# The masked key copies of an attention unit, all four on GpSimd

### What is the reference?

```python
for d in range(DEPTH):                                   # DEPTH = 4
    qkv = jnp.einsum('ble,fe->blf', x, Wqkv[d]) + bqkv[d]
    q = qkv[..., :E].reshape(B, L, HEADS, hd).transpose(0, 2, 1, 3)
    k = qkv[..., E:2 * E].reshape(B, L, HEADS, hd).transpose(0, 2, 1, 3)
    logits = jnp.einsum('bhqd,bhkd->bhqk', q, k) * inv_sqrt_hd
    A = jax.nn.softmax(logits, axis=-1).mean(axis=1)
    A = jnp.where(triu & (A != 0), -jnp.inf, A)
    W = jax.nn.softmax(A + pos[None], axis=-1)
    sa = jnp.einsum('bqk,bke->bqe', W, x)
    x = _ln(x + sa, g1[d], bt1[d])
    ...
```

### What does the change do?

ScalarE's `keys` segment goes, GpSimd's makes all four copies, the scores wait for GpSimd's signal alone, and the table gives GpSimd's segment a length of 2.8 us. The plan is worked out anew from that table, so the order of all engines' lists can differ. Ahead of the first `head` step of a unit VectorE gets a wait for the end of the steps of earlier units that read `A8` and write `U8`.

```diff
-    "keys": "act 1.3 | act.projk; pool 1.4 | act.projk",
-    "soft0": "pe .65 | act.projq act.keys pool.keys <act.soft3; dve .75 | pe.soft0; act 2.4 | dve.soft0 <dve.head1",
+    "keys": "pool 2.8 | act.projk",
+    "soft0": "pe .65 | act.projq pool.keys <act.soft3; dve .75 | pe.soft0; act 2.4 | dve.soft0 <dve.head1",
...
                 if seg == "keys":
                     for R in jobs(it, "projk", h, l, "k0", "k1"):
                         pool.wait_ge(R.drained, R.nth)
-                    for k in range(ACT_KEYS, HROWS):
+                    for k in range(HROWS):
                         i = pool.tensor_scalar(kX[h][:, :, k, :], kP[h][:], c_("rowmask")[:, k:k + 1], 1.0, ALU.mult,
                                                ALU.mult)
                     i.then_inc(kx_pool.sem, 1)
...
-                elif seg == "keys":
-                    for R in jobs(it, "projk", h, l, "k0", "k1"):
-                        act.wait_ge(R.drained, R.nth)
-                    for k in range(ACT_KEYS):
-                        act.activation(kX[h][:, :, k, :], kP[h][:], ACT.Copy, scale=c_("rowmask")[:, k:k + 1]
-                                       ).then_inc(kx_act.sem, 1)
...
             def heads(it, n, h, t):
                 g = (n * TILES + t) % XB
+                if t == 0:
+                    dve.wait_ge(u_in.sem, u_in.at(it, n, 0))
                 dve.wait_ge(p_mul.sem, p_mul.at(it, n, t + 1))
...
                     if t == 0:
-                        pe.wait_ge(kx_act.sem, kx_act.at(it, n))
                         pe.wait_ge(kx_pool.sem, kx_pool.at(it, n))
```

More of the change, by code:

```diff
@@ L42 @@
 HROWS = HEADS // 2
-ACT_KEYS = 2
 CONST = {}
@@ L486, in vit_kernel @@
         s_full = signal("s_full", TILES)
-        kx_act = signal("kx_act", ACT_KEYS)
         kx_pool = signal("kx_pool")
```

### Where does the old version spend its time?

One profiled execution on the slowest core, in us unless ns is written; L12 is line 12 of the kernel. 1 busy time (PEld: TensorE's weight loads), 2 busy tenths in 40 slices (PEclk: granted clock), 3 DMA queues, 4 the chain that ended last, 5 costly groups with the idle time before them and its releaser, 6 DMA issues.

```text
span 1255.2 us, 24000 instructions
## 1 busy us (share of the span) xinstructions
PE 1059.4 (84%) x7576; PEld 843.7 (67%) x7576; DVE 851.4 (68%) x3096; ACT 844.1 (67%) x3545; POOL 427.9 (34%) x403
## 2 busy tenths in 40 slices
PE   6999898887788787999999976687878797599998
PEld 5777776555666565878987854465656565477886
DVE  0376767878888888966554548777888787963221
ACT  0456586879899997656546276878899997543321
POOL 1122344435545554411122043335454544310000
PEclk9999998889999999999999987787999998796856
DMA  9743222100000000121111100000000000000000
GB/s 352 296 155 111 84 78 78 39 1 1 1 2 2 2 1 2 40 78 49 39 48 48 48 1 1 1 1 1 1 2 2 1 2 1 1 1 4 14 1 18
DMA packets 14003, 50.42 MB, mean 40 GB/s; under 512 B 1975, under 2 KB 8376, under 8 KB 9144
## 3 DMA queue, kind: packets, MB, share of 16 engines
q1 hardware_dynamic: 11960, 42.85, 9.6%
q10 hardware_dynamic: 1920, 6.05, 1.3%
HBM read 46.76 MB, written 2.13 MB: 39 GB/s over the span
## 4 chain that ended last, share of the span: by engine, by line
PE 45%; DVE 27%; ACT 21%; issue 4%; DMA 2%; POOL 1%; DVEq 0%; SPq 0%; ACTq 0%; POOLq 0%
ACT P L744 12%; PE ring L1341 8%; PE pp L1185 7%; DVE st L875 4%; DVE nn L1042 4%; PE ring L1329 3%; PE ring L1443 3%; DVE A L909 3%; PE ring L1432 3%; DVE nn L1050 3%; PE ring L1228 2%; DVE mx L935 2%; PE S L1245 2%; ACT hT L795 2%; PE ring L1421 2%
## 5 line engine op out<-in xcount | busy, mean ns | idle before, releaser
L744 ACT ACTIVATE P<-S,mx 128x65 f32<-128x65 f32 x1024 | 304.4, 323 | 54.6 <-DVE mx L935 53.6
L615 POOL TENSOR_TENSOR P<-P,sm 128x520 f32<-128x520 f32 x128 | 135.6, 1059 | 322.0 <-DVE sm L904 322.0
L744 ACT ACTIVATION_READ_ACCUMULATOR P<-S,mx 128x1 f32 x1024 | 219.8, 215 | 0.0
L1185 PE MATMUL pp<-wpm,pix 128*128 128x128 f32 x1152 | 154.4, 287 | 23.2 <-DMA pixr<-x_rest 13.3
L1341 PE MATMUL ring<-w2s,hT 128*128 128x128 f32 (+1 forms) x1280 | 165.2, 284 | 9.3 <-DVE LC L984 4.9
L1185 PEld LDWEIGHTS pp<-wpm,pix 128*128 128x128 f32 x1152 | 143.2, 199 | 35.9 <-issue 31.7
L1341 PEld LDWEIGHTS ring<-w2s,hT 128*128 128x128 f32 (+1 forms) x1280 | 147.9, 178 | 26.7 <-issue 17.1
L1329 PE MATMUL ring<-xT,w1s 128*128 128x264 f32 (+1 forms) x512 | 149.8, 420 | 7.1 <-ACT xT L677 2.2
L909 DVE TENSOR_REDUCE A<-P 128x65 f32<-128x520 f32 x128 | 137.6, 1075 | 13.8 <-POOL P L615 13.7
L1245 PE MATMUL S<-kX,qT 64*64 64x260 f32 x1024 | 91.0, 426 | 56.1 <-ACT P L744 47.0
L795 ACT ACTIVATE hT<-ring,vec 128x256 f32<-128x256 f32 (+1 forms) x256 | 109.2, 481 | 22.7 <-PE ring L1329 22.6
(11 more groups left out here) (163 smaller groups left out, 2120.1 us busy)
## 6 DMA issues: line engine op xcount, KB each, us to landing
pix<-x_main SPq DMA_DIRECT2D x32, 1152.0 KB, 5.0
out<-nn SPq DMA_DIRECT2D x16, 128.0 KB
row<-rows ACTq DMA_DIRECT2D x1, 1536.0 KB, 9.6
wpm<-wp_main SPq DMA_DIRECT2D x1, 1152.0 KB
w1s<-w ACTq DMA_DIRECT2D x1, 1024.0 KB, 15.5
w2s<-w ACTq DMA_DIRECT2D x1, 1024.0 KB, 19.4
ew1s<-ew ACTq DMA_DIRECT2D x1, 1024.0 KB, 25.2
ew2s<-ew ACTq DMA_DIRECT2D x1, 1024.0 KB, 25.8
```

The lines of the kernel that those rows point to most:

```text
L615: pool.tensor_tensor(P[g][:], P[g][:], sm[g][:].unsqueeze(2).broadcast_to([D, HEADS, SEQ]), ALU.mult).then_inc(p_mul.sem, 1)
L744: i = act.activation(P[g][:, k, :], S[:, k // 4, SEQ * (k % 4):SEQ * (k % 4 + 1)], ACT.Exp, bias=mx[g][:, k:k + 1], accum_out=sm[g][:, k:k ...
L1185: mm(pp[:, 0:D], pix[i][:, k, :], wpm[:, k, :], start=(k == 0), stop=False)
```

### What were the times without the change?

| what | value |
|---|---|
| time, median of three runs | 1257.93 us |
| time of the profiled execution / its span | 1256.99 us / 1255.2 us |
| busy: TensorE matmul | 1059.4 us (84% of the span) |
| busy: VectorE | 851.4 us (68%) |
| busy: ScalarE | 844.1 us (67%) |
| busy: GpSimd | 427.9 us (34%) |
| score matmuls `S<-kX,qT` (L1245), TensorE busy | 91.0 us |
| exponentials `P<-S,mx` (L744), ScalarE idle just before them | 54.6 us |

### What was predicted before the run?

No engine is full; a mixed chain (TensorE 45%, VectorE 27%, ScalarE 21%, GpSimd 1%) sets the end. 1258 - 15 + 12 gives about 1255, less 1 us for other streams moving up: 1254 us, range 1239 to 1272 us.

### Did it help?

Change in run time: +5.3%.

The changed kernel takes 1321.73 us (median of three runs, 1317.87 to 1322.13) against 1257.93 us: a ratio of 1.0532, with a 95% interval of 1.0435 to 1.0628. It is slower by 63.8 us, outside the predicted range.

A forecast was written before the change was run, and what follows sets the result against it.

The forecast's parts named there:

- the size given to the new order: Lists of all engines: the new lists shuffle the order, estimated at some ten us either way, left out of the sum.
- The latency term: First scores of a unit: four copies in a row start them 1.42 us later, 45 us over 32 units, about 12 counted.
- The forecast's way to slower: First scores late by the whole 1.42 us in all 32 units, only ScalarE's 15 us back: about 1288 us.
- The gain of 15 us from ScalarE: Attention stages: 47.0 us of copies leave ScalarE, 31% of its work is on the chain, so about 15 us gained.
- GpSimd has the room: Attention stages, 880 to 1075 us: GpSimd is busy for 98 of 195 us, so it can take 45.3 us of copies.

### Why was the prediction wrong?

**The main cause of the slower time is the new order of the work.** With the lists of the changed kernel but two copies on ScalarE and two on GpSimd, as before, the kernel took 1318.2 us against 1256.3 us: the lists alone cost 62 us, where the whole change cost 64. With the changed kernel's lists and copies made by halves, so that the first scores wait less, it took 1322.5 us, no different from the change itself. The costs do not add up: with the old lists the four copies on GpSimd alone cost 36 us (1292.0 us).

**The step that failed most was the size given to the new order.** The prediction left it out of its sum and put the shuffle of the lists at "some ten us either way", with no row behind the figure. It cost 62 us. The old order held a rhythm: at the end of the first round the gap from one unit's scores to the next unit's was 9.7 to 10.4 us, unit after unit. With the new lists it is 8 to 20 us, in nearly the same sequence whether the copies are split between two engines, whole or made by halves. Four streams share one set of `qT`, `kP`, `kX` and `S`, and with in-order lists a wait of one engine can become a wait of the others. The planner takes the segment that can start earliest, and what still follows a segment counts only to break ties. Small steps throw it: 0.2 us more in the table for ScalarE's pair, with the copies where they were (and the changed kernel's wait of VectorE), cost 3.4% (1301.6 us), and 0.05 us more for GpSimd's copies made the changed kernel 1362.4 us. Which single exchange of segments breaks the rhythm was not traced.

**The latency term was mis-sized too: 12 us forecast.** The prediction let the first scores of a unit start 1.42 us later, 45 us over 32 units, and counted 27% of it. With the old lists kept and four whole copies on GpSimd the kernel took 1292.0 us (1277.6 to 1297.4); with the copies made by halves, 1263.4 us (1258.1 to 1269.4). So there the part of the wait that halves take away is worth about 29 us. Nothing hid it: in the trace with whole copies the last copy came 3.80 us after the last piece of the keys on average, 2.10 us before the change, and the gaps at the end of the first round grew from some 10.1 to some 12.1 us in every unit. The prediction reasoned from a row in which the scores wait for a copy 12 times that in the other 20 of 32 units something else comes last. But that row counts only where the copies ended TensorE's idle time. In the traces the first score matmul came a median of 0.26 us after the last copy before the change, and 0.15 us after: the copies were last, or nearly last, in most units. The forecast's way to slower, 1288 us, had this mechanism (first scores late by the whole 1.42 us in all 32 units), and with the old lists the kernel came near it at 1292.0 us. That figure also held 15 us of gain from ScalarE, which no run shows, so the nearness is partly luck. In the changed kernel the term is hidden: the new lists wait 18.8 us for copies where the old ones wait 56.3 us, and taking most of that wait away brought nothing.

The Trainium skill, "Perfetto Trace Analysis", section "Optimizing Scalar/DVE Operations", advises, for ScalarE and VectorE where they are not saturated but cause bubbles on others, that "breaking up instructions may allow work to be completed sooner". With the old lists the times agree for GpSimd's copies (1292.0 to 1263.4 us). With the new lists nothing was gained (1321.7 and 1322.5 us), though TensorE's wait for the copies fell from 18.8 to 3.9 us.

**The gain of 15 us from ScalarE was not shown.** The prediction took ScalarE's 31% share on the chain of its 47.0 us of copies. With the old lists and halves, ScalarE is relieved (805.3 us busy against 844.1) and the kernel is still 0.6% slower than before. The scores wait 25.8 us for copies there, 17.3 us more than the 8.5 us before, so some gain may hide behind it: the first scores still start later, as the first halves of all four copies were done 2.79 us after the last piece of the keys on average, and the two pairs before the change after 2.10 us. So a share of the chain did not give the gain here.

**What was right.** The median copy costs about the same on either engine (734 and 706 ns), and GpSimd has the room: it is busy for 36% of the span after the change. Neither decided the time. The sums of medians, 47.0 us off ScalarE and 45.3 us onto GpSimd, differ a little from the busy time of these copies: 43.4 us on ScalarE before, and 99.5 us on GpSimd after in place of 49.6 us.

**The wait that the change puts ahead of VectorE's first `head` step** is no rival. It waits for VectorE's own earlier steps. In the changed kernel VectorE was idle for 29.6 us before the `head` operations, and 29.4 us of that ended with GpSimd's product. The wait is also in the kernel with the old lists and halves, which is 7 us above the kernel before.

**How the loss shows on TensorE.** The span grew by 65.1 us: 32.0 us of idle time, and 33.1 us more busy time for the same 7576 matmuls. The kernels with broken rhythm have the low clocks (0.863 to 0.889 in the profiled executions), those with the old lists and four copies the higher ones (0.897 and 0.914). The clock and the gaps move together, and no run separates them.

**VectorE's 29.6 us** have two parts. With the new lists it was busy for 867.0 us with two copies on GpSimd and 881.0 us with four, so about 14 us go with the copies and about 16 us with the lists. The operations that grew most have the same median as before, but more of their instances run long. Two of them, minimum/median/maximum ns, first in the kernel before and then in the changed one:

```profile
L888 DVE TENSOR_SCALAR r<-nn,mv,rs x64: 305/335/1466, 93.8 to 1108.3; 128x128 f32<-128x128 f32 x64
L996 DVE TENSOR_TENSOR U<-U,A x32: 428/428/430, 69.0 to 1086.6; 128x260 f32<-128x260 f32 x32
```

```profile
L880 DVE TENSOR_SCALAR r<-nn,mv,rs x64: 286/336/2146, 94.7 to 1171.0; 128x128 f32<-128x128 f32 x64
L990 DVE TENSOR_TENSOR U<-U,A x32: 428/430/1557, 68.8 to 1141.1; 128x260 f32<-128x260 f32 x32
```

Of the first, 3 instances before and 8 after took over 200 ns more than the median; of the second, none before and 14 after. Each of these 25 overlaps a GpSimd instruction in the trace and ends just after one: 0.08 to 0.09 us for the first operation, 0.27 to 0.29 us for the second. Beside 13 of those 14 a key copy was running. Both the lists and the copies count: of the second operation 2 instances ran long with the new lists and two copies on GpSimd, and none with the old lists and four. The Trainium skill, "SBUF — State Buffer", section "Who interferes with whom", says that VectorE and GpSimd share a pair of ports, that a VectorE `tensor_scalar` in a two-port mode contends with GpSimd, and an operation with two SBUF inputs with a GpSimd instruction that reads SBUF, and that whichever issues first holds the pair for the whole instruction while the other is blocked. These overlaps agree with it; which mode the `tensor_scalar` ran in is not shown, and no run here took the contention away by itself.

### What carries over to other kernels?

Where a greedy planner orders the work, a change of its table is two changes: the work moves, and every list is drawn anew. Test them apart, with the old lists on the new work and the new lists on the old work, before the engine assignment is judged; here the lists were worth 62 us, six times what was allowed for them. Where a buffer that all streams share is filled by several instructions in a row, try to signal its first half early: with the old lists that took 29 us off, with the new ones nothing.

### What did the runs show of the hardware?

A GpSimd copy of half the size is not half as long: 483 ns median at 128x260 against 706 ns at 128x520, so making four copies in eight pieces costs 32 us more of GpSimd over the kernel. A VectorE instruction that runs beside a GpSimd instruction can last until that one has ended: a `tensor_scalar` with a median of 336 ns took 2146 ns, until 0.09 us after the second of two GpSimd instructions beside it. And the same 7576 matmuls were busy for 1049.9 to 1104.9 us in the profiled executions, which differ in lists, in copies and in the granted clock (0.914 and 0.863 at the two ends).
